# The layer norm of stages 1 to 3 as rows turned in 32x32 blocks and spread through main memory, with the hooks of the first stage moved

## What was changed

`turned` names the groups of which the norm is made in the new way: all of stage 1, and all but the last of stages 2 and 3 (22 of the 32). For them the variance is four products with 32 columns of the mean matrix as weights, which write 128 variances into one 32-row quarter of T each; VectorE turns T in 32x32 blocks, adds eps to every 32nd column; GpSimd raises those four columns; VectorE turns back; the queue of SyncE stores four rows of 512 bytes to main memory, waits for them, and loads them into all 128 partitions of `rstd_wide` (the tile of `sq`); VectorE multiplies. No step of these runs `spread` on TensorE. The step `xo` of these groups is hung later. In stage 0, where the norm stays as it was, the tail's steps are hung at later chunks, and `logit` and `sig` of a group move from the end of the next group into the one after it. In stage 2 the routing steps follow the later `xo`.

```diff
 TAIL0_AT = (
     ("o", ("upd", 3, 0), 0),
-    ("amean", ("sc", 1, 1), 1), ("ac", ("sc", 1, 1), 1), ("asq", ("sc", 1, 1), 1), ("avar", ("upd", 0, 0), 1),
-    ("ave", ("q", 0, 0), 1), ("apow", ("q", 0, 0), 1), ("abc", ("sc", 2, 0), 1), ("an", ("sc", 2, 1), 1),
-    ("agb", ("sc", 2, 1), 1), ("aog", ("sc", 2, 2), 1), ("ax", ("sc", 2, 3), 1), ("awo", ("upd", 1, 0), 1),
-    ("r", ("upd", 1, 0), 1), ("sq", ("upd", 1, 0), 1), ("var", ("pv", 2, 0), 1), ("ve", ("sc", 3, 2), 1),
-    ("pow", ("sc", 3, 2), 1), ("bc", ("kv", 0, 0), 1), ("xo", ("sc", 4, 0), 1), ("logit", ("upd", 3, 0), 1),
-    ("sig", ("upd", 3, 0), 1),
-    (0, ("sc", 1, 1), 2), (1, ("sc", 1, 2), 2), (2, ("q", 0, 0), 2), (3, ("sc", 2, 0), 2), (4, ("sc", 2, 3), 2),
-    (5, ("upd", 1, 0), 2), (6, ("sc", 3, 1), 2), (7, ("sc", 3, 3), 2), (8, ("kv", 0, 0), 2),
-    ("cwT", ("sc", 4, 1), 2), ("cw", ("sc", 4, 1), 2),
+    ("amean", ("pv", 0, 0), 1), ("ac", ("pv", 0, 0), 1), ("asq", ("pv", 0, 0), 1), ("avar", ("q", 0, 0), 1),
+    ("ave", ("k", 0, 0), 1), ("apow", ("k", 0, 0), 1), ("abc", ("sc", 2, 2), 1), ("an", ("sc", 2, 3), 1),
+    ("agb", ("sc", 2, 3), 1), ("aog", ("sc", 3, 0), 1), ("ax", ("pv", 2, 0), 1), ("awo", ("sc", 3, 2), 1),
+    ("r", ("upd", 2, 0), 1), ("sq", ("upd", 2, 0), 1), ("var", ("sc", 4, 0), 1), ("ve", ("sc", 4, 1), 1),
+    ("pow", ("sc", 4, 1), 1), ("bc", ("upd", 3, 0), 1), ("xo", ("kv", 1, 0), 1),
+    ("logit", ("sc", 1, 2), 2), ("sig", ("sc", 1, 2), 2), (0, ("upd", 0, 0), 2), (1, ("sc", 2, 1), 2),
+    (2, ("upd", 1, 0), 2), (3, ("upd", 1, 0), 2), (4, ("sc", 3, 1), 2), (5, ("sc", 3, 3), 2), (6, ("kv", 0, 0), 2),
+    (7, ("gate", 0, 0), 2), (8, ("sc", 4, 1), 2), ("cwT", ("kv", 1, 0), 2), ("cw", ("kv", 1, 0), 2),
 )
...
 TAIL1_END = (("h1", 0), ("d0", 1), ("h2", 1), ("d1", 2), ("d2", 4), ("r", 6), ("sq", 6), ("var", 9), ("ve", 9),
-             ("pow", 9), ("bc", 13), ("xo", 13))
+             ("pow", 9), ("rt", 12), ("xo", 23))
...
-    ("pow", ("num", 1, 1)), ("bc", ("num", 1, 3)), ("xo", ("num", 1, 3)),
-    ("logit", ("kv", 3, 0)), ("sig", ("kv", 3, 1)), (0, ("kT", 3, 0)), (1, ("num", 2, 0)), (2, ("num", 2, 1)),
-    (3, ("num", 2, 2)), (4, ("num", 2, 3)), (5, ("den", 2, 0)), (6, ("U", 2, 0)), (7, ("U", 2, 1)),
-    (8, ("num", 3, 1)), ("cwT", ("num", 3, 3)), ("cw", ("den", 3, 0)),
+    ("pow", ("num", 1, 1)), ("rt", ("num", 1, 3)), ("xo", ("kT", 3, 1)),
+    ("logit", ("num", 2, 1)), ("sig", ("num", 2, 1)), (0, ("num", 2, 2)), (1, ("num", 2, 3)), (2, ("den", 2, 0)),
+    (3, ("U", 2, 0)), (4, ("U", 2, 1)), (5, ("num", 3, 0)), (6, ("num", 3, 1)), (7, ("num", 3, 2)),
+    (8, ("num", 3, 3)), ("cwT", ("U", 3, 0)), ("cw", ("U", 3, 1)),
...
     (("h1", 2), ("d0", 6), ("h2", 0), ("d1", 1), ("d2", 2), ("r", 3), ("sq", 1),
-     ("var", 2), ("ve", 0), ("pow", 1.5), ("bc", 6), ("xo", 0)),
+     ("var", 2), ("ve", 0), ("pow", 1.5), ("rt", 4), ("xo", 22)),
...
-    (("h1", 0), ("d0", 2), ("h2", 2), ("d1", 1.5), ("d2", 2.5), ("r", 2), ("sq", 3),
-     ("var", 3.5), ("ve", 0.5), ("pow", 0), ("bc", 6), ("xo", 0)),
+    (("h1", 0), ("d0", 2), ("h2", 2), ("d1", 1.5), ("d2", 2.5), ("r", 2), ("sq", 2.5),
+     ("var", 3), ("ve", 0.5), ("pow", 0), ("rt", 2.5), ("bc", 0), ("xo", 15.5)),
...
+def turned(stage, g):
+
+    return stage > 0 and not (stage >= 2 and g == NG - 1)
...
+        var_col = var_turned[:, :].rearrange("p (q j) -> p q j", j=32)[:, :, 0]
+        rstd_col = rstd_turned[:, :].rearrange("p (q j) -> p q j", j=32)[:, :, 0]
+        rstd_wide = sq
+        rstd_list = nc.dram_tensor("rstd_list", (NC, CH), F32)
...
+                if k == "rt" and turned(stage, g):
+                    sp.wait_ge(t_rt, turned_before(stage, g) + 1)
+                    sp.wait_ge(t_xo, tails(stage, g))
+                    sp.dma_start(rstd_list[:, :], rstd_rows[0:P:32, :])                      .then_inc(d_list, 16)
+                    sp.wait_ge(d_list, 16 * (turned_before(stage, g) + 1))
+                    sp.dma_start(rstd_wide[:, :], rstd_list[:, :].rearrange("c t -> (c t)")[None, :].to_broadcast([P, GROUP]))                      .then_inc(d_rows, 16)
...
-                    variance(t_var)
-                elif k == "bc":
+                    if turned(stage, g):
+                        for c in range(NC):
+                            last = pe.matmul(T[32 * c:32 * c + 32, 0:CH], mean_w[:, 0:32], sq[:, c * CH:(c + 1) * CH],
+                                             start=True, stop=True)
+                        last.then_inc(t_var, 1)
+                    else:
+                        variance(t_var)
+                elif k == "bc" and not turned(stage, g):
...
                 elif k == "ve":
                     dve.wait_ge(t_var, n + 1)
-                    dve.tensor_scalar(var[:, :], T[:, 0:NC], 1e-5, None, ALU.add).then_inc(t_ve, 1)
+                    if turned(stage, g):
+                        dve.transpose(var_turned[:, :], T[:, 0:CH]).then_inc(t_vt, 1)
+                        dve.wait_ge(t_vt, turned_before(stage, g) + 1)
+                        dve.tensor_scalar(var_col, var_col, 1e-5, None, ALU.add).then_inc(t_ve, 1)
+                    else:
+                        dve.tensor_scalar(var[:, :], T[:, 0:NC], 1e-5, None, ALU.add).then_inc(t_ve, 1)
+                elif k == "rt" and turned(stage, g):
...
+                    dve.wait_ge(t_rs, n + 1)
+                    dve.transpose(rstd_rows[:, :], rstd_turned[:, :]).then_inc(t_rt, 1)
                 elif k == "xo":
-                    dve.wait_ge(t_bc, n + 1)
-                    dve.tensor_tensor(XT[:, cols(g)], r[:, :], T[:, :], ALU.mult).then_inc(t_xo, 1)
+                    if turned(stage, g):
+                        dve.wait_ge(d_rows, 16 * (turned_before(stage, g) + 1))
+                        spread_rstd = rstd_wide
+                    else:
+                        dve.wait_ge(t_bc, spread_before(stage, g) + 1)
+                        spread_rstd = T
+                    dve.tensor_tensor(XT[:, cols(g)], r[:, :], spread_rstd[:, :], ALU.mult).then_inc(t_xo, 1)
```

More of the change, by code:

```diff
@@ L139 @@
     ("o", ("upd", 3, 0), 0),
[5 rows of a table removed]
-    ("sig", ("upd", 3, 0), 1),
[3 rows of a table removed]
[8 rows of a table added]
 )
 TAIL0_END = (
[L153 to L158, removed]
+    ("amean", 7, 1), ("ac", 7, 1), ("asq", 7, 1), ("logit", 6, 2), ("sig", 6, 2), (0, 6, 4), ("avar", 7, 6), (1, 6, 6),
+    ("ave", 7, 7), ("apow", 7, 7), (2, 6, 9), ("abc", 7, 11), ("an", 7, 12), ("agb", 7, 12), (3, 6, 13), ("aog", 7, 14),
+    ("ax", 7, 15), (4, 6, 16), ("awo", 7, 17), ("r", 7, 18), ("sq", 7, 18), (5, 6, 19), ("var", 7, 22), (6, 6, 22),
+    ("ve", 7, 23), ("pow", 7, 23), (7, 6, 25), ("bc", 7, 28), ("xo", 7, 29), (8, 6, 30), ("cwT", 6, 35), ("cw", 6, 35),
+    ("logit", 7, 37), ("sig", 7, 37), (0, 7, 40), (1, 7, 43), (2, 7, 46), (3, 7, 48), (4, 7, 50), (5, 7, 52),
+    (6, 7, 54), (7, 7, 57), (8, 7, 60), ("cwT", 7, 65), ("cw", 7, 65),
 )
 TAIL1_END = (("h1", 0), ("d0", 1), ("h2", 1), ("d1", 2), ("d2", 4), ("r", 6), ("sq", 6), ("var", 9), ("ve", 9),
-             ("pow", 9), ("bc", 13), ("xo", 13))
+             ("pow", 9), ("rt", 12), ("xo", 23))
 TAIL2_END = (
@@ L304, with turned_before, spread_before @@
 ROUTE_OPS = ((2, 3, 3, 1, 1, 1, 3, 3, 4), (4, 3, 3, 3, 2, 1, 3, 3, 4))
+def turned(stage, g):
+    return stage > 0 and not (stage >= 2 and g == NG - 1)
+def turned_before(stage, g):
+    return NG * (stage - 1) + g - (stage == 3)
+def spread_before(stage, g):
+    return g if stage == 0 else NG + (stage == 3)
 def following(stage, g):
@@ L518, in build @@
         var = sb("var", [P, NC])
+        var_turned, rstd_turned = sb("var_turned", [P, CH]), sb("rstd_turned", [P, CH])
+        rstd_rows = var_turned
+        var_col = var_turned[:, :].rearrange("p (q j) -> p q j", j=32)[:, :, 0]
+        rstd_col = rstd_turned[:, :].rearrange("p (q j) -> p q j", j=32)[:, :, 0]
+        rstd_wide = sq
+        rstd_list = nc.dram_tensor("rstd_list", (NC, CH), F32)
         rstd = sb("rstd", [P, NC])
@@ L598, in build @@
         d_den = [sem(f"c_denominator_rows_stored{b}") for b in range(2)]
+        d_list, d_rows = sem("rstd_rows_stored"), sem("rstd_rows_spread")
+        t_vt, t_rt = sem("t_var_turned"), sem("t_rstd_turned")
+        init_turned = sem("rstd_turned_zeroed")
         d_rb = [sem(f"c_denominator_rows_spread{b}") for b in range(2)]
@@ L1588, in tail @@
                     dve.wait_ge(t_var, n + 1)
-                    dve.tensor_scalar(var[:, :], T[:, 0:NC], 1e-5, None, ALU.add).then_inc(t_ve, 1)
-                elif k == "xo":
-                    dve.wait_ge(t_bc, n + 1)
-                    dve.tensor_tensor(XT[:, cols(g)], r[:, :], T[:, :], ALU.mult).then_inc(t_xo, 1)
+                    if turned(stage, g):
[5 more added lines that the diff above has]
+                elif k == "rt" and turned(stage, g):
+                    if turned_before(stage, g) == 0:
+                        dve.wait_ge(init_turned, 1)
+                    dve.wait_ge(t_rs, n + 1)
```

(11 more changed lines are left out.)

## What the kernel has to compute

```python
def _layernorm(x, axis=-1, eps=1e-05):
    m = jnp.mean(x, axis=axis, keepdims=True)
    v = jnp.var(x, axis=axis, keepdims=True)
    return (x - m) / jnp.sqrt(v + eps)

x = _layernorm(x + _L0_attn_ref(x, ...))   # stage 0: decayed linear attention, 16 heads of 8, chunks of 128
x = _layernorm(x + _L0_ffn_ref(x, ...))    # stage 1: 32 routed experts (8 chosen) + shared one
x = _layernorm(x + _L1_attn_ref(x, ...))   # stage 2: linear attention, 16 heads of 64, chunks of 128
x = _layernorm(x + _L1_ffn_ref(x, ...))    # stage 3: 16 routed experts (4 chosen) + shared one
```

## Baseline

| | |
|---|---|
| median of 3 executions | 1408.26 us (1406.56 to 1414.17) |
| profiled execution, its own time | 1408.64 us |
| its span | 1406.9 us |
| TensorE busy | 1313.0 us, 93% |
| VectorE busy | 861.0 us, 61% |
| ScalarE busy | 628.7 us, 45% |
| GpSimd busy | 382.7 us, 27% |
| TensorE busy in 0 to 300 us (about stage 0), granted clock | 253.7 of 300.0 us, 0.95 |
| in 300 to 640 us (about stage 1) | 332.3 of 340.0 us, 1.00 |
| in 640 to 1165 us (about stage 2) | 512.0 of 525.0 us, 1.00 |
| in 1165 to 1407 us (about stage 3) | 215.0 of 242.0 us, 0.95 |
| VectorE busy in 0 to 300 and in 640 to 1165 us | 213.0 and 314.1 us |

### Profiler output for the unedited kernel

The page is one execution under the profiler, slowest core; times in us unless marked ns, Lnnn a source line. Parts: engine busy times, 40 slices in busy tenths (PEclk is TensorE's granted clock), DMA queues, the critical chain, the costliest instruction groups (busy, mean ns, idle before and its releaser), DMA issues.

```text
span 1406.9 us, 28336 instructions
## 1 busy us (share of the span) xinstructions
PE 1313.0 (93%) x11314; PEld 945.9 (67%) x11314; DVE 861.0 (61%) x2073; ACT 628.7 (45%) x1140; POOL 382.7 (27%) x350
## 2 busy tenths in 40 slices
PE   6988898789999999999999999999999996899997
PEld 4656666567777777767766666666666674577775
DVE  4677777687655655555447575747475747555553
ACT  4433334254554555465435353535353433344443
POOL 1111211165565555640000000000000000356564
PEclk9999999899999999999999999999999998999999
DMA  7000000100000000000211010111020111000000
GB/s 254 2 1 1 1 2 1 46 1 2 0 1 0 1 0 1 1 1 25 74 43 47 23 48 23 44 27 45 25 46 25 39 36 46 1 8 16 8 16 15
DMA packets 27802, 35.05 MB, mean 25 GB/s; under 512 B 4016, under 2 KB 25528, under 8 KB 26936
## 3 DMA queue, kind: packets, MB, share of 16 engines
q1 hardware_dynamic: 27672, 33.25, 8.4%
HBM read 29.05 MB, written 4.19 MB: 24 GB/s over the span
## 4 chain that ended last, share of the span: by engine, by line
PE 73%; DVE 13%; issue 7%; ACT 3%; POOL 3%; DMA 1%; DVEq 0%; POOLq 0%; SPq 0%; ACTq 0%
PE bank L715 12%; PE bank L717 11%; PE bank L716 11%; PE bank L917 4%; PE bank L1015 4%; PE bank L764 4%; PE bank L895 4%; PE bank L908 3%; PE bank L975 3%; PE bank L848 3%; PE bank L936 2%; PE bank L969 2%; PE bank L881 2%; PE bank L929 2%; DVE top L1507 1%
## 5 line engine op out<-in xcount | busy, mean ns | idle before, releaser
L1387 DVE TENSOR_TENSOR ft<-fs,bank 128x512 f32<-128x512 f32 x192 | 132.1, 688 | 185.2 <-PE bank L717 183.3
L1155 ACT ACTIVATE fs<-bank 128x512 f32<-128x512 f32 x208 | 124.4, 598 | 265.9 <-PE bank L717 265.9
L1618 POOL TENSOR_TENSOR h_lo<-y_or_h,h_hi 128x512 fp32r<-128x512 f32 x144 | 185.6, 1291 | 195.6 <-ACT h_hi L1077 195.2
L717 PE MATMUL bank<-x_hi_r,w_lo 128*128 128x512 f32 x480 | 189.9, 396 | 0.0
L1180 ACT ACTIVATE fs<-bank 128x512 f32<-128x512 f32 x128 | 76.7, 599 | 174.8 <-PE bank L717 174.7
L1425 DVE TENSOR_TENSOR probs<-bank,cst 128x512 f32<-128x512 f32 x128 | 82.2, 685 | 70.7 <-PE bank L895 70.4
L1300 DVE TENSOR_TENSOR probs<-bank,cst 128x512 f32<-128x512 f32 x128 | 85.1, 687 | 63.9 <-PE bank L764 62.7
L1612 POOL TENSOR_TENSOR x_lo<-XT,x_hi_r 128x512 fp32r<-128x512 f32 x24 | 30.8, 1285 | 339.2 <-ACT x_hi_r L1067 339.2
L717 PEld LDWEIGHTS bank<-x_hi_r,w_lo 128*128 128x128 f32 x480 | 90.5, 189 | 21.5
L1618 POOL TENSOR_TENSOR h_lo<-probs,h_hi 128x512 fp32r<-128x512 f32 x64 | 82.9, 1295 | 76.9 <-ACT h_hi L1077 76.8
L715 PE MATMUL bank<-x_hi_r,w_hi 128*128 128x512 f32 x208 | 92.3, 444 | 3.6 <-DVE probs L1387 2.6
(11 more groups left out here) (233 smaller groups left out, 2969.8 us busy)
## 6 DMA issues: line engine op xcount, KB each, us to landing
arena<-den_rows SPq DMA_DIRECT2D x32, 256.0 KB, 5.3
w_ffn<-den_rows SPq DMA_DIRECT2D x32, 256.0 KB, 5.5
w_ffn<-in_w SPq DMA_DIRECT2D x1, 3264.0 KB, 20.9
den_rows<-rden SPq DMA_DIRECT2D x32, 64.0 KB, 1.5
out<-XT SPq DMA_DIRECT2D x8, 256.0 KB, 2.1
XT<-in_x SPq DMA_DIRECT2D x1, 1792.0 KB, 9.0
w_ffn<-in_w SPq DMA_DIRECT2D x1, 1728.0 KB, 12.9
arena<-in_w SPq DMA_DIRECT2D x1, 1536.0 KB, 6.6
```

The costliest lines, as they stand in the source:

```text
L717: return pe.matmul(out_, w_rest, x, start=False, stop=stop)
L1155: act.activation(fs[:, s % 2, :], bank[s % 2][:, :], ACT.Silu).then_inc(f_s[i], 1)
L1387: dve.tensor_tensor(dst, fs[:, s % 2, :], bank[2 + s % 2][:, :], ALU.mult).then_inc(f_t[i], 1)
L1618: pool.tensor_tensor(h_lo[:, s % 3, :], fh[s % 3], h_hi[:, s % 3, :].bitcast(F32), ALU.subtract).then_inc(f_hl[i], 1)
```

## Measured

The kernel now needs 1.4% less time.

The changed kernel took 1389.89 us (median; 1388.17 to 1393.04) against 1409.63 us of the kernel before in the same comparison: ratio 0.986, 95% interval 0.9825 to 0.9895, so 19.7 us or 1.4% faster. The profiled execution took 1393.04 us, its span is 1391.3 us (1408.64 and 1406.9 before). The prediction said 1375 us.

A forecast was written before the change was run, and what follows sets the result against it. TensorE was taken as the bound in stages 1 to 3; -29 (work off it) - 3 (waits) - 5 (stage 0) + 4 (trip through memory) = -33 us gave 1375 us, range 1358 to 1396.

The forecast's parts named there:

- TensorE is the bound in stages 1 to 3, and what leaves its queue leaves the time: TensorE, busy 98% in stages 1 and 2, 89% in stage 3: removed work saves time one for one unless something holds it up.
- The work taken off TensorE: Norm of 22 groups: no spread of rstd (0.82 us), variance 0.28 instead of 0.80 us; 1.34 us a group, 29 us.
- 3 us for the waits: TensorE's waits for rstd ahead of the spread go too where the spread went: about 3 us of gain.
- 4 us for the trip through memory: Norm's store and spread, about 7 us, mostly hidden by the later `xo`; 4 us of cost for the queue shared with denominators.
- strongest way to the other side: Stage 2: norm's trip takes 14 us, VectorE waits in `xo`, TensorE starves 4.5 us in 7 groups; stage 0 adds 10: 1418 us.
- 5 us from stage 0: Stage 0: later tail steps shrink the 15.7 us of waits for the first norm's rstd; 5 us of gain counted.

## Looking back

### Why the prediction was right in direction and range, and promised too large a gain

The forecast was 1375 us (1358 to 1396), 33 us of gain; 1389.9 us and 19.7 us came, at a ratio of 0.986 (0.9825 to 0.9895). The main cause of the shortfall is that in stage 2 the moved routing steps of VectorE hold up TensorE by 3.0 us a group, 21 us in all. A steady group below is one in the middle of a stage, measured from one norm's last product (`xo`) to the next group's.

- **"TensorE is the bound in stages 1 to 3, and what leaves its queue leaves the time": held in stages 1 and 3.** Steady groups there became shorter by 1.23 and 2.12 us. In stage 2 TensorE's work fell by 1.5 us a group, but the condition, "as long as nothing else starts to hold it up", failed: its idle time rose from 1.5 to 3.9 us.
- **The work taken off TensorE, put at 1.34 us a group (29 us in all) and 3 us for the waits: too small, and uneven.** In stage 1 the variance went from 0.80 to 0.35 us (0.28 were counted) and the spread's 0.82 us away: 1.27 by those two, 1.23 measured. Stage 3 gave 2.12 us: there the spread had waited 0.29 us for rstd, the product behind it began 0.91 us after it, and the variance went from 0.88 to 0.35 us; these make 1.7 us, and the rest wasn't followed. Stage 2 gives 2.1 us too once nothing hides it (70.46 to 68.35 us a group, with the routing steps back). In all 8 x 1.23 + 14 x 2.12 = 39.5 us, where the prediction had 32.
- **The step that failed: the costs counted against the gain, 4 us for the trip through memory and nothing for the moved routing steps.** In stage 2 the norm comes later, so the change hung the routing steps of VectorE later as well and closer together, and they stood in front of `den` (the attention's denominators), `S` (its state) and their own last step, for which TensorE then waited. With these steps put back at their old places, the norm kept on its trip and `xo`, `logit` and `sig` hung a little earlier to make room, the kernel took 1369.8 us, 20.1 less than the changed one, and a steady group of stage 2 68.35 instead of 71.38 us. With the norm of that stage put back and the late places kept, the group took 73.11 us against 70.46 before. 3.0 us times 7 groups is 21 us. Both runs move or keep the place of `xo` together with the routing steps; that it is the latter, the changed kernel's timeline shows, where they and not `xo` stand ahead of the waits. The diff showed the new places plainly; VectorE's 60% busy in this stage was weighed only against the two turns, when what counts is what stands before `den` in its order.
- **The trip itself, put at 4 us: nothing that TensorE feels.** From the issue of the store to the landed spread it took 1.6 + 3.1 us, where the denominators' 1.5 and 5.3 had been taken for it. It holds back the spread of the denominators by 1.3 to 1.6 us once a group. In the changed kernel VectorE waits 0.6 us a group for that spread, `xo` never waited for its rows, and without any trip in stage 2 TensorE's idle time was the same 3.9 us a group. Of the strongest way to the other side (1418 us, VectorE stuck in `xo`) nothing happened, though its other half, TensorE starved by VectorE in stage 2, did, by another cause.
- **"5 us from stage 0": nothing that can be measured.** The 15.7 us of waits for rstd shrank to 0.9, but the new tables alone on the kernel before gave a ratio of 0.9989 (0.9967 to 1.001): TensorE now waits for the scores' inputs and the state, 29.3 us where it was 12.2. Here a wait that went, in a stage where VectorE is 71% busy, came back behind other results of VectorE. Which of the moved steps brings it back wasn't tried.

Summed by measured steady groups: -9.8 (stage 1) - 14.8 (stage 3) - 14.8 (stage 2's norm) + 21.2 (its routing steps) + 0 (stage 0) = -18.2 us, against -19.7 measured.

That the time fell into the range is in part luck. With the 32 us of gain as counted, 21 lost in stage 2 and nothing from stage 0 or for the trip, 1408 - 32 + 21 = 1397 us would have come, just outside; the gain that was counted too small made up for it.

VectorE's two turns in 32x32 blocks cost 0.31 us each. The Trainium skill, "VectorE: DVE Perf Modes", section "The three transpose paths", has 311 ns for 128x128 of bf16 in 32x32 blocks; here 128x128 of fp32 took 310 ns out of PSUM and 308 ns out of SBUF, so the trace agrees, with the wider type as well.

### What to carry to other kernels

When a change makes a value arrive later, look at what must be moved with it. Each moved step takes a new place in its engine's order, and its price is the result that the bound engine waits for next behind it, not its own duration or the engine's busy share: here 3.0 us a group, with VectorE 60% busy. Work taken off the bound engine paid in full in this kernel wherever nothing new held that engine up, with the waits that stood ahead of it, and the round trip through memory cost TensorE nothing where its consumer was hung 5 us or more behind its store. Compare the length of a steady group, stage by stage: here it showed a loss of 21 us that the total hid behind a gain nearly twice as large.

### What the runs showed of the hardware

VectorE's last product of the norm now reads two operands from SBUF (`r` and the spread row) where it read one from PSUM. In stage 2 it takes 0.68 us, as before; in all the 14 steady groups of stages 1 and 3 it takes 1.08. The timelines of the changed kernel, VectorE and GpSimd in stage 1, then VectorE in stage 2, where GpSimd has nothing to do at that time:

```profile
398.19 1.30 POOL L1668 TENSOR_TENSOR h_lo<-probs,h_hi 128x512 fp32r<-128x512 f32 x1 [1.02 <-ACT h_hi L1112]
398.36 0.68 DVE L1396 TENSOR_TENSOR y_or_h<-ft,bank 128x512 f32<-128x512 f32 x1
398.95 1.08 DVE L1642 TENSOR_TENSOR XT<-r,sq 128x512 f32<-128x512 f32 x1
```
```profile
943.55 0.68 DVE L1642 TENSOR_TENSOR XT<-r,sq 128x512 f32<-128x512 f32 x1
```

The product with one PSUM operand runs beside GpSimd's subtraction at 0.68 us; the one with two SBUF operands ends 0.54 us after GpSimd does, as if most of it had run only then. The Trainium skill, "SBUF — State Buffer", section "SBUF: two separate sides", says that a VectorE operation with two SBUF inputs and a GpSimd operation that reads SBUF take a shared pair of ports in turns, whole instructions at a time. The trace agrees in direction; the added time is 0.40 us. It also fits that in another run, where one such product began only 0.19 us before the end of GpSimd's subtraction (1243.12 and 1243.31), it took 0.73 us and so again ended 0.54 us after it. It cost nothing that was seen here: the groups with 1.08 us, in stages 1 and 3, are those that became shorter.

A product of 32 columns of weights with 128 columns of data, four of them on the four column quarters, held TensorE for 0.35 us, less than half of four products of 128x128 weights with a single column (0.80 us). One weight load of the old form took 0.19 us, one of the new 0.11; how much of the difference is the load's, no run shows.
